# Expert biases written into PSUM by ScalarE, and two of 64 steps taken through all experts

### Which function is being tuned?

```python
xW = einsum('ntd,dh->nth', x, Wx) + b            # 128 x 64 x 256
h_t = tanh(h_{t-1} @ Wh + xW_t)                  # 64 steps, h_0 = cond
logits = h @ router_w.T + router_b               # 8 experts
w, e = max(softmax(logits)), argmax(logits)
out = x + (h @ expert_w[e].T + expert_b[e]) * w
```

### Which lines change?

Three edits. A tile's bias is no longer a matmul: ScalarE copies the expert's bias row, which a new 1 MB load has spread over all partitions, into the tile's PSUM bank, and the six matmuls add to it. The tokens of steps 62 and 63 are not sorted: their rows are neither scattered nor loaded back, and 69 tiles are left, up to step 92. Instead each of these two steps is multiplied by all 8 experts (16 products of six matmuls, placed at steps 65 to 87), and VectorE copies, under a mask, the rows that chose that expert. ScalarE stores the two outputs with plain DMAs. The preparation of bias parts in the early steps and the last, ninth table are gone; the eighth becomes the final one.

```diff
-NT = NTOK // P + E - 1
+OWN = 2
+TS = T - OWN
+NT = TS + E - 1
-ENDS = (4, 8, 12, 16, 20, 24, 28, 32, 36, 40, 44, 48, 52, 56, 60, 62, 64)
-TABLES = (12, 20, 28, 36, 44, 52, 56, 62, 64)
+ENDS = (4, 8, 12, 16, 20, 24, 28, 32, 36, 40, 44, 48, 52, 56, 60, 62)
+TABLES = (12, 20, 28, 36, 44, 52, 56, 62)
-COPY = {12: 17, 62: 64, 64: 67}
+COPY = {12: 17, 62: 65}
...
+NOWN = OWN * E
+OWN_AT = {T + 1 + i * (LAST - 4 - T) // NOWN: i for i in range(NOWN)}
...
 # SyncE
+                if t == 8:
+                    sp.dma_start(be[:, :], be_all).then_inc(be_in, 16)
...
 # ScalarE
-            def bias_high(n):
...
-            def bias_row(n):
...
+            def seed_tile(q, at):
...
+                if made_before[q] is not None:
+                    act.wait_ge(t_o, made_before[q] + 1)
+                elif q:
+                    act.wait_ge(lg_ready, T - 1)
+                nc.scalar.copy(made[q][:, 0:D], be[:, bass.ds(at, D)]).then_inc(t_seeded, 1)
+
+            def seed_own(i):
+                e = i % E
+                if i == 0:
+                    act.wait_ge(lg_ready, T)
+                else:
+                    act.wait_ge(own_taken, i)
+                nc.scalar.copy(own_bank, be[:, e * D:(e + 1) * D]).then_inc(own_seeded, 1)
...
                 if t not in TILE_AT and SEEDED <= t + NA <= T:
                     seed(t + NA)
+                q = TILE_AT.get(t)
+                if q is not None:
+                    seed_tile(q, matrix_at[q - FIRST[ROUND_OF[q]]])
                 q = TILE_AT.get(t + 1)
                 if q is not None:
                     tile_high(q)
...
+                if t in OWN_AT:
+                    seed_own(OWN_AT[t])
...
+            for m in range(OWN):
+                act.wait_ge(own_ready, m + 1)
+                act.dma_start(out[:, TS + m, :], own_out[:, m, :]).then_inc(own_stored, 16)
 # VectorE
+            def take_own(i):
+                m, e = divmod(i, E)
...
+                dve.wait_ge(own_made, i + 1)
+                V.copy_predicated(own_y[:, m, :], own_oh[:, m, e:e + 1].bitcast(U32).to_broadcast([P, D]),
+                                  own_bank).then_inc(own_taken, 1)
+                if e == E - 1:
...
+                    V.scalar_tensor_tensor(out=own_out[:, m, :], in0=own_y[:, m, :], scalar=own_w[:, m:m + 1],
+                                           in1=rows[v][:, s, COL_X:COL_X + D], op0=ALU.mult,
+                                           op1=ALU.add).then_inc(own_ready, 1)
...
+                if t in OWN_AT:
+                    take_own(OWN_AT[t])
 # TensorE
             def product(q, at):
...
-                if made_before[q] is not None:
-                    pe.wait_ge(t_o, made_before[q] + 1)
-                elif q:
-
-                    pe.wait_ge(lg_ready, T - 1)
-                mm(a, two_ones[:, :], be_parts[:, cols], start=True)
+                pe.wait_ge(t_seeded, q + 1)
                 pe.wait_ge(t_hi, q + 1)
...
+            def apply_own(i):
+                m, e = divmod(i, E)
+                cols = slice(e * D, (e + 1) * D)
+                pe.wait_ge(own_seeded, i + 1)
+                for k in range(KC):
+                    mm(own_bank, own_hi[m][:, k, :], we_hi[k][:, cols])
+                    mm(own_bank, own_hi[m][:, k, :], we_lo[k][:, cols])
+                for k in range(KC):
+                    last = mm(own_bank, own_lo[m][:, k, :], we_hi[k][:, cols], stop=(k == KC - 1))
+                last.then_inc(own_made, 1)
...
+                if t in OWN_AT:
+                    apply_own(OWN_AT[t])
```

More of the change, by code:

```diff
@@ L53 @@
 PLACE = {n + (2 if n < SLOW else 1): r for r, n in enumerate(ENDS)}
[L56 to L59, removed]
-COPY = {12: 17, 62: 64, 64: 67}
-COUNT_ON = {12: 18, 52: 56, 62: 64}
+PART_A = {12: 14, 62: 63}
+PART_B = {12: 15, 62: 63}
+PART_C = {12: 15, 62: 63}
+PART_D = {12: 16, 62: 64}
+COPY = {12: 17, 62: 65}
+COUNT_ON = {12: 18, 52: 56}
 for _n in TABLES:
@@ L97, with rnn_moe_kernel @@
 NA = 3
-def rnn_moe_kernel(nc, xT, x, cT, Wx, WhR, b2, b_all, weT, be, out):
+def rnn_moe_kernel(nc, xT, x, cT, Wx, WhR, b2, b_all, weT, be_all, out):
     ctx = ExitStack()
@@ L128, in rnn_moe_kernel @@
         we_lo = [sb(f"we_lo{k}", [P, E * D], F32R) for k in range(KC)]
-        be_parts = sb("be_parts", [P, E * D], F32R)
+        be = sb("be", [P, E * D])
         ident = sb("ident", [P, P])
@@ L149, in rnn_moe_kernel @@
         hl = sb("hl", [P, KC, P], F32R)
+        own_hi = [sb(f"own_hi{m}", [P, KC, P], F32R) for m in range(OWN)]
+        own_lo = [sb(f"own_lo{m}", [P, KC, P], F32R) for m in range(OWN)]
+        own_oh = sb("own_oh", [P, OWN, E])
+        own_w = sb("own_w", [P, OWN])
+        own_y = sb("own_y", [P, OWN, D])
+        own_out = sb("own_out", [P, OWN, D])
         logit = sb("logit", [P, T, E])
@@ L191, in rnn_moe_kernel @@
         we = ring[:, 0:KC * E * D].rearrange("p (k m) -> p k m", k=KC)
-        be2 = ring[0:2, KC * E * D:(KC + 1) * E * D]
-        be_hi = sb("be_hi", [2, 512], F32R)
         tile_id = sb("tile_id", [P, NF], U32)
@@ L236, in rnn_moe_kernel @@
         we_ready = sem("we_ready")
-        be_hi_ready = sem("be_hi_ready")
-        be_lo_ready = sem("be_lo_ready")
-        be_ready = sem("be_ready")
+        banks_begun = sem("banks_begun")
         xhi_ready = sem("xhi_ready")
@@ L268, in rnn_moe_kernel @@
         t_lo = sem("t_lo")
+        t_seeded = sem("t_seeded")
         t_y = sem("t_y")
@@ L271, in rnn_moe_kernel @@
         t_out = [sem(f"t_out{i}") for i in range(RO)]
+        own_oh_ready = sem("own_oh_ready")
+        own_w_ready = sem("own_w_ready")
+        own_seeded = sem("own_seeded")
+        own_made = sem("own_made")
+        own_taken = sem("own_taken")
+        own_ready = sem("own_ready")
+        own_stored = sem("own_stored")
         def unit(t):
@@ L277, in members, with parts_of_h @@
             return (ENDS[r - 1] if r else 0), ENDS[r]
+        def parts_of_h(t):
+            return (hh, hl) if t < TS else (own_hi[t - TS], own_lo[t - TS])
+        own_bank = acc[T % NA][:, 0:D]
         def banks(during, after, begin):
@@ L329, in _ @@
             load_group(2)
-            sp.dma_start(be2, be).then_inc(be_in, 16)
             sp.dma_start(bias[:, :], b_all).then_inc(b_all_in, 16)
@@ L353, in _ @@
                         while landed < TABLES[j]:
-                            sp.wait_ge(scat[landed // GS % NU], (landed // GS // NU + 1) * (16 * GS))
+                            rows_in = min(GS, TS - landed)
+                            sp.wait_ge(scat[landed // GS % NU], landed // GS // NU * (16 * GS) + 16 * rows_in)
                             landed += GS
@@ L388, in _ @@
             pool.memset(tile_cols[:, :], 0.0)
-            pool.memset(done_plus[:, :], (3 * P - 1) / (2.0 * P))
-            pool.memset(be_parts[:, :].bitcast(F32), 0.0).then_inc(consts, 1)
+            pool.memset(own_y[:, :, :], 0.0)
+            pool.memset(done_plus[:, :], (3 * P - 1) / (2.0 * P)).then_inc(consts, 1)
             last_token = pool.to_reg(NTOK - 1)
@@ L474, in h_high @@
                     act.wait_ge(tr_ready, KC * t + k + 1)
-                    nc.scalar.copy(hh[:, k, :], hTp[k][:, 0:P]).then_inc(hi_ready, 1)
+                    nc.scalar.copy(parts_of_h(t)[0][:, k, :], hTp[k][:, 0:P]).then_inc(hi_ready, 1)
             def experts_high(n):
@@ L481, in experts_high @@
                 nc.scalar.copy(we_hi[k][:, at:at + 512], we[:, k, at:at + 512]).then_inc(we_hi_ready, 1)
-            def bias_high(n):
[L484 to L489, removed]
-            def bias_row(n):
-                cols = slice(n * 512, (n + 1) * 512)
-                act.wait_ge(be_lo_ready, n + 1)
-                nc.scalar.copy(be_parts[0:1, cols], be_hi[0:1, :].bitcast(F32)).then_inc(be_ready, 1)
             def exps(r):
@@ L506, in tile_high @@
                                turned[q][:, 0:D]).then_inc(t_hi, 1)
+            def seed_tile(q, at):
+                if q == 0:
+                    act.wait_ge(be_in, 16)
+                    act.wait_ge(banks_begun, 1)
+                if made_before[q] is not None:
[10 more added lines that the diff above has]
+                nc.scalar.copy(own_bank, be[:, e * D:(e + 1) * D]).then_inc(own_seeded, 1)
             x_high(1)
-            for t in range(LAST):
+            matrix_at = []
+            for t in range(LAST + 1):
                 if t < T:
@@ L528, in _ @@
                     experts_high((t - 3 + 1) // 2 if t % 4 == 0 else (t - 3) // 2)
[L529 to L532, removed]
-                if t == T:
-                    exps(CHOOSE[T])
+                if q is not None and q in FIRST:
+                    j = ROUND_OF[q]
+                    act.wait_ge(tab_ready, j + 1)
+                    matrix_at = entries(act, 1, j, 0, FIRST[j + 1] - FIRST[j], (E - 1) * D)
+                if t in OWN_AT:
+                    seed_own(OWN_AT[t])
+                if t == T:
+                    act.wait_ge(d_ready, len(ENDS) + 1)
```

(73 more changed lines are left out.)

### What did one profiled run look like?

How to read it: one execution, slowest core, us unless ns; L and a number is a source line. 1 busy time by engine, 2 the same in 40 slices (tenths; PEclk the granted TensorE clock), 3 DMA queues, 4 the chain that set the end, 5 groups by cost and what they waited for, 6 DMA issues and landing times.

```text
span 236.3 us, 5831 instructions
## 1 busy us (share of the span) xinstructions
PE 211.5 (90%) x1708; PEld 198.2 (84%) x1708; DVE 167.5 (71%) x721; ACT 122.1 (52%) x436; POOL 142.8 (60%) x168
## 2 busy tenths in 40 slices
PE   7799999999999899999999999999995998999400
PEld 3688888878899799999999999999984897899400
DVE  1446787886698678679877886888799856799500
ACT  2377787763756666656656575756451122333100
POOL 8000256335556476767776777777767776777750
PEclk9799999999999999999999999999999579999965
DMA  6999998668997999999899989947987459996210
GB/s 190 400 395 392 349 372 255 230 254 269 367 317 243 330 354 347 285 353 329 332 287 395 309 292 298 371 168 236 358 278 261 172 182 381 375 291 214 89 44 0
DMA packets 31814, 67.13 MB, mean 284 GB/s; under 512 B 4257, under 2 KB 13221, under 8 KB 31654
## 3 DMA queue, kind: packets, MB, share of 16 engines
q1 hardware_dynamic: 22836, 40.65, 52.7%
q0 software_dynamic: 8528, 25.70, 27.4%
q10 hardware_dynamic: 420, 0.40, 0.6%
HBM read 38.89 MB, written 28.77 MB: 286 GB/s over the span
## 4 chain that ended last, share of the span: by engine, by line
PE 81%; DVE 6%; DMA 4%; issue 2%; POOL 2%; ACT 1%; ACTq 0%; DVEq 0%; POOLq 0%
PE acc L760 47%; PE py L760 18%; PE hTp L809 7%; PE tTp L849 5%; DMA whr<-WhR 2%; PE prk L760 2%; POOL out L410 2%; PE hTp L849 2%; DVE hs_lo L697 1%; DVE tile_out L709 1%; DMA out<-tile_out,tile_id 1%; DVE hl L573 1%; ACT hs_hi L505 1%; ACT hh L475 0%; DVE scan L647 0%
## 5 line engine op out<-in xcount | busy, mean ns | idle before, releaser
L400 POOL DMA_INDIRECT sorted_rows<-rows,slot x64 | 67.0, 1046 | 60.7 <-DVE slot L627 43.3
L410 POOL DMA_INDIRECT out<-tile_out,ring x55 | 54.5, 992 | 19.6 <-issue 13.7
L457 ACT ACTIVATE rows<-acc 128x256 f32<-128x256 f32 x64 | 24.5, 383 | 42.5 <-PE acc L760 42.5
L573 DVE TENSOR_TENSOR hl<-hTp,hh 128x128 fp32r<-128x128 f32 x128 | 31.0, 284 | 18.1 <-ACT hh L475 17.5
L760 PE MATMUL acc<-wx_lo,x_hi 128*128 128x256 f32 x124 | 40.2, 324 | 0.0
L709 DVE SCALAR_TENSOR_TENSOR tile_out<-py,ring 128x256 f32<-128x256 f32 x52 | 25.1, 484 | 19.3 <-PE py L760 18.9
L760 PE MATMUL acc<-whr_hi,hh 128*128 128x264 f32 (+1 forms) x128 | 36.6, 306 | 0.1
L475 ACT CAST hh<-hTp 128x128 fp32r<-128x128 f32 x128 | 27.8, 269 | 15.5 <-PE hTp L809 15.3
L760 PE MATMUL acc<-whr_lo,hh 128*128 128x264 f32 (+1 forms) x128 | 33.8, 285 | 0.0
L760 PE MATMUL acc<-wx_hi,x_hi 128*128 128x256 f32 x124 | 32.3, 282 | 0.0
L760 PE MATMUL acc<-whr_hi,hl 128*128 128x264 f32 (+1 forms) x128 | 26.6, 289 | 1.5 <-issue 1.1
(11 more groups left out here) (127 smaller groups left out, 507.3 us busy)
## 6 DMA issues: line engine op xcount, KB each, us to landing
ring<-sorted_rows SPq DMA_DIRECT2D x71, 264.0 KB, 4.8
rows<-x SPq DMA_DIRECT2D x16, 512.0 KB, 8.5
xg<-xT SPq DMA_DIRECT2D x15, 512.0 KB, 5.6
sorted_rows<-filler SPq DMA_DIRECT2D x8, 264.0 KB, 8.2
ring<-weT SPq DMA_DIRECT2D x1, 2048.0 KB, 11.8
sorted_rows<-rows,slot POOLq DMA_INDIRECT x64, 5.0
out<-tile_out,ring POOLq DMA_INDIRECT x55, 3.4
xg<-xT SPq DMA_DIRECT2D x1, 384.0 KB, 6.2
```

The costliest lines, as they stand in the source:

```text
L400: pool.indirect_dma_start(out=srt[:, :], out_offset=bass.IndirectOffsetOnAxis(ap=slot[:, t:t + 1], axis=0), in_=rows[v][:, s, :], in_offse ...
L410: pool.indirect_dma_start(out=out_rows, out_offset=bass.IndirectOffsetOnAxis(ap=index, axis=0), in_=tile_out[q % RO][:, :], in_offset=None ...
L457: nc.scalar.activation(rows[v][:, s, 0:D], acc[t % NA][:, 0:D], ACT.Tanh).then_inc(h_ready, 1)
L573: V.tensor_tensor(hl[:, k, :], hTp[k][:, 0:P], hh[:, k, :].bitcast(F32), ALU.subtract).then_inc(lo_ready, 1)
```

### How long did it take before?

| what | value |
|---|---|
| median of 3 runs | 236.51 us (236.22 to 236.94) |
| profiled execution's own time | 238.0 us |
| its span | 236.3 us |
| TensorE (PE) busy | 211.5 us, 90% |
| VectorE (DVE) busy | 167.5 us, 71% |
| GpSimd (POOL) busy | 142.8 us, 60% |
| ScalarE (ACT) busy | 122.1 us, 52% |
| mean granted TensorE clock | 0.951 |
| indirect scatters on POOL | 64 of rows, 71 of results |

### Faster or slower?

New time over old: 1.0424, so slower.

The changed kernel takes 246.25 us (median of 4 runs, 245.98 to 246.72) against 236.37 us before: a ratio of 1.0424, 95% interval 1.0374 to 1.0475. It is slower, by 9.9 us. The profiled spans are 236.3 and 244.6 us. They differ by less than the times, because the profiled execution of before reached step 22 at 60.9 us, and those of all other kernels here at 57.9 to 59.4 us.

What follows compares the result with a forecast made beforehand. The prediction took TensorE to bound the recurrence and GpSimd the stretch after it. Its sum was 236.5 - 4 (bias matmuls) - 5.2 (scatters) + 2 (clock and waits) = 229.3 us, range 225.5 to 234.0.

Steps and rivals of the forecast that it cites:

- TensorE is full in the recurrence, and a bias matmul less is worth 0.12 us per tile: Recurrence, steps 22 to 63: one matmul of seven fewer for about 40 tiles, ending it 4.7 us earlier.
- ScalarE's copy of 0.38 us should mostly fit into its idle time, so 4 us remain: Recurrence: ScalarE, busy 18.96 of 30 us, absorbs most of one copy per tile; 4 us of the 4.7 gained are counted.
- Behind the recurrence GpSimd is the limit, so four scatters less save 5.2 us: From 173.75 to 228.8 us GpSimd issues a scatter every 1.29 us; removing four saves 5.2 us.
- The 16 products, 11.4 us at full rate, should mostly stay hidden behind GpSimd's backlog: After the recurrence: TensorE's some 37 us of work at full clock mostly hides beside GpSimd's about 49 us.
- 2 charged: After the recurrence: 2 us added for a half-speed clock with more TensorE work and new waits between three engines.
- The bias matmuls that are gone from that stretch count as time: After the recurrence: TensorE loses two tiles and the remaining tiles' bias matmuls, leaving some 37 us at full clock.
- The strongest way to a slower kernel: Recurrence: ScalarE's copy, between casts and next tanh, lengthens each of 40 steps; 10.4 us more, 241.7 us total; slower 0.08.

### Why was the prediction wrong?

The prediction was 229.3 us, faster; the changed kernel took 246.25 us against 236.37, slower by 9.9 us. The main cause is the order of two instructions in ScalarE's queue. The bias copy of a tile waits until VectorE has finished the tile before, and the cast of the next tile, ready by then, was issued behind that wait. With only these two exchanged up to step 63 the kernel took 237.27 us, a ratio of 1.0004 (0.9964 to 1.0043) to before where the change had 1.0424, and the recurrence from step 22 to 63 went from 120.1 to 110.8 us. A second loss is then left, 4.3 us behind the recurrence, and it eats up what the recurrence gains.

Point by point:

- **TensorE is full in the recurrence, and a bias matmul less is worth 0.12 us per tile: right, but not sufficient.** The product did shrink, from 0.83 us for seven matmuls to 0.70 us for six. With the order put right the recurrence took 110.8 and 112.9 us in two traces, against 114.0 before: a gain of 1.1 to 3.2 us of the 4.7 forecast for the matmuls.
- **ScalarE's copy of 0.38 us should mostly fit into its idle time, so 4 us remain: this step failed.** Its busy time was judged, and its queue was not. As for time alone, the step was sound: a spare copy of 0.42 us at the same place in the kernel before, which waits for no other engine, left it at a ratio of 1.0015 (0.9979 to 1.0051). But the real copy brought a wait with it. Before, TensorE's queue had the wait for the finished tile, just ahead of the product, and stood there for 1.9 us in the whole kernel. Now ScalarE waited for it, with the next cast behind it, and VectorE stood waiting for that cast: 13.4 us of the stretch from 60 to 170 us instead of 0.3. VectorE's remaining work of the step, the finishing of the next tile included, came later, and that held up the next bias copy. The engines, none of them full, waited for one another in a circle: the recurrence took 120.1 us, where it had 114.0 and 110 was forecast. The Trainium skill says in "PSUM — Partial Sum Buffer", section "Engine vs sequencer instructions", that ScalarE's and VectorE's queues are strict FIFO; the trace agrees, with each cast starting about 0.31 us after the start of the late bias copy ahead of it.
- **Behind the recurrence GpSimd is the limit, so four scatters less save 5.2 us: this step failed too.** It was the limit before, but by little: from 205 to 220 us of that trace TensorE was busy for 15.00 of 15 us too, and the last tile was finished at 222.0 us, only 5.8 us ahead of the last scatter. The 16 products of the unsorted steps, less the matmuls that went away, are about 5.9 us of added work by the same rows (an estimate: 11.4 - 2.1 for two tiles - 3.4 for 29 bias matmuls), which uses up that lead. With the two steps unsorted and all biases still matmuls, TensorE was busy for 30.00 of 30 us there and GpSimd for 18.71, and the stretch from the last tanh to the end took 63.1 us against 61.4. Four scatters less pay little once another engine sets the pace.
- **The 16 products, 11.4 us at full rate, should mostly stay hidden behind GpSimd's backlog: wrong.** The comparison of 37 us of TensorE's work with 49 us of GpSimd's left out that TensorE gets going only late, after waits for tables and choices, and then at half clock (granted 0.50 from 185 to 190 us, as before the change). What that cost can be estimated from the kernel before: 31 tiles of 1.05 us (0.83 of product, 0.22 of transposes) are 32.6 us, but TensorE took 46.5 us for them, from the last tanh at 174.9 to 221.4 us. With these 14 us the 37 become 51, and nothing stays hidden behind 49. In the changed kernel the stretch took 65.9 us: 4.5 us more, where the prediction's 5.2 gained and 2 charged make 3.2 us less.
- **The bias matmuls that are gone from that stretch count as time: mis-sized.** With every bias a matmul, three steps with two of those products took 4.78 us, five bias matmuls among them; in the changed kernel they took 4.86 us with none. The matmuls and transposes of three steps without bias matmuls are about 4.2 us (4.78 less five times 0.12); the other 0.65 us went to waits, above all for ScalarE's bias of the products, which stood behind the cast of the next tile. With those copies ahead of the cast, and the tiles' bias copies behind it up to step 63, three steps took 4.71 us, and the kernel 235.38 us, a ratio of 0.9966 (0.9934 to 0.9999). Without the move of those copies it was 4.86 us and 1.0004 (0.9964 to 1.0043), so little is shown to be won by it, and some 0.5 us of waits in three steps remained: all 16 products use one PSUM bank, and masked copy, bias copy and product follow one another there.
- **The strongest way to a slower kernel**, all of the copy's time on the path of each step, 241.7 us, named the right place and the wrong mechanism. Its price was the copy's length less the matmul's, 10.4 us over the recurrence; the spare copy shows that this length costs next to nothing. What was paid was the wait: the recurrence grew by 6.1 us, less than that price. The kernel still came out above 241.7 us because the stretch behind the recurrence became 4.5 us longer, where 5.2 us less had been counted.

The two parts do not add up: the biases by ScalarE alone cost 2.1% (1.0206), the unsorted steps alone 1.1% (1.0112), both together 4.2%. Part of the rest is that the products of the unsorted steps take their biases from ScalarE's queue as well. Another part may be that ScalarE, which read no table before, now reads each new table's entries to find the expert's bias. In the changed kernel this read stands once in the chain that ended last, behind the recurrence (start, length, what; ACTq is ScalarE's queue):

```profile
201.59 1.24 ACTq L321
```

Neither part was run by itself. Nor was it found why two traces of the same recurrence differ by 2.1 us; most of that lies in steps 28, 36 and 44, where a new table's entries are read.

### What carries over to other kernels?

When work moves to an engine with idle time, ask first what it waits for and what will stand behind it in that engine's queue; only then count busy time. An instruction that waits for another engine is best tried behind those that could go without that wait, and exchanging two lines is a cheap test: in the recurrence here it was worth 9 us. And a scatter or matmul taken from the limiting engine is worth its length only up to the point where the next engine becomes the limit, so the work added elsewhere has to be laid on the time line, start and clock included, not only summed.

### What did the runs show of the hardware?

- A ScalarE copy of 128x256 float32 into PSUM took 0.38 us and the next instruction in the queue started 0.31 us after the copy's own start, so a chain of copies is a little faster than the sum of their rows.
- VectorE's masked copy of 128x256 float32 out of PSUM took 0.45 us, about as long as its other passes over a tile (0.42 and 0.48 us).
- A product of six matmuls takes 0.71 us in a stream, but 0.98 us in the chain when it had to wait for a bias copy just before it. The product of seven with its bias as a matmul took 0.83 us in the stream.
